# Two streams in place of four stretches, and copies of transposed rows on ScalarE, in a two-layer sequence kernel

### Which function is being tuned?

```python
# layer 0, of every batch
mx = layernorm(x) * (1 + sc_msa) + s_msa
i, f = bitlinear(mx, wi, ni), sigmoid(bitlinear(mx, wf, nf))
o = scan(silu(i) * (1 - f), f)                      # h[t] = f[t] * h[t-1] + i[t]
o = rmsnorm(o, gn) * silu(bitlinear(mx, wg, ng))
x = x + g_msa * bitlinear(o, wo, no_)
m = layernorm(x) * (1 + sc_mlp) + s_mlp
gate, y = split(bitlinear(m, wm1, nm1))
x = x + g_mlp * bitlinear(silu(gate) * y, wm2, nm2)
# layer 1, of every batch
xm = modulate(layernorm(x), sh_msa, sc_msa)
q, k, v = xm @ Wq + bq, xm @ Wk + bk, xm @ Wv + bv  # 16 heads of 16
x = x + g_msa * (softmax(q @ k.T / 16) @ v @ Wo + bo)
xm2 = modulate(layernorm(x), sh_mlp, sc_mlp)
x = x + g_mlp * (gelu(xm2 @ W1 + b1) @ W2 + b2)
```

### Which lines change?

The five copies `take_qT` of each batch are taken out of VectorE's generator and put into ScalarE's, as activations with Copy: the first three behind the four sums of squares, the others behind the later sums. On each engine, two generators now run over the whole program: `evens` (layer 0 of batches 0, 2, 3, then layer 1 of batch 3) and `odds` (layer 0 of batch 1, then layer 1 of batches 0, 1, 2). One string of digits per engine merges them. VectorE's and GpSimd's steps between layers become steps of a stream, and GpSimd's fill of `b1_["Va"]` waits for the last reads of layer 0 itself. In the streams of TensorE, VectorE and ScalarE `constants_ready(...)` is called without `yield from`; as it is a generator, that issues no wait. The order of the transfers on SyncE stays.

```diff
-FIRST = {
...
-LAST = {
-    "tensor": "1011011011001100011011110010100001010011100010001010101010101010011010101010101010011000100010001100"
...
+ORDER = {
+    "tensor": "0001000100101000000001111010111011100111111100000011111100000000000201111001101121211011021000110100"
...
-            def take_qT(v, job, n, b):
-                l0.wait_filled(v, job, b)
-                v.tensor_copy(qT[:, n, :, :].rearrange("p c l -> p (c l)"), half_int(job)).then_inc(l0.freed(job), 1)
+            def take_qT(act, job, n, b):
+                l0.wait_filled(act, job, b)
+                act.activation(qT[:, n, :, :].rearrange("p c l -> p (c l)"), half_int(job), ACT.Copy).then_inc(l0.freed(job), 1)
...
-                take_qT(v, "qT0", 0, b)
...
                     mean_square(act, t, mx[:, t, :], D, ss[:, t:t + 1]).then_inc(ss_set, 1)
 
+                for n in range(3):
+                    yield
+                    take_qT(act, f"qT{n}", n, b)
...
+                yield
+                take_qT(act, "qTo", 0, b)
...
+                yield
+                take_qT(act, "qTm", 1, b)
...
+        def constants_ready(engine):
+
+            engine.wait_ge(consts_in, N_CONSTS)
+            engine.wait_ge(pool_consts, POOL_CONSTS)
+            yield
...
-            in_turn(a0["tensor"](pe, 0), a1["tensor"](pe, 0), vectors_tensor(pe), order=FIRST["tensor"])
-            pe.wait_ge(consts_in, N_CONSTS)
-            pe.wait_ge(pool_consts, POOL_CONSTS)
-            in_turn(a0["tensor"](pe, 1), b0["tensor"](pe, 0), order=SECOND["tensor"])
-            in_turn(a0["tensor"](pe, 2), b0["tensor"](pe, 1), order=THIRD["tensor"])
-            in_turn(b0["tensor"](pe, 2), b1_["tensor"](pe, 0), order=LAST["tensor"])
+
+            def evens_tensor():
+                for b in range(3):
+                    yield from a0["tensor"](pe, b)
+                    yield
+                yield from b1_["tensor"](pe, 0)
+
+            def odds_tensor():
+                yield from a1["tensor"](pe, 0)
+                yield
+                constants_ready(pe)
+                for b in range(3):
+                    yield from b0["tensor"](pe, b)
+                    yield
+
+            in_turn(evens_tensor(), odds_tensor(), vectors_tensor(pe), order=ORDER["tensor"])
...
+            def evens_pool():
+                for b, batch in enumerate((0, 2, 3)):
+                    yield from a0["pool"](pool, b, batch)
+                    yield
+                for job in ("mo2", "hT3", "mo3"):
+                    a0["l0"].wait_read(pool, job, 2)
+                pool.memset(b1_["Va"][:, :, :, DH:], 1.0).then_inc(b1_["ones_set"], 1)
+                yield
+                yield from b1_["pool"](pool, 0, 3)
```

More of the change, by code:

```diff
@@ L638 @@
-LAST = {
-    "tensor": "1011011011001100011011110010100001010011100010001010101010101010011010101010101010011000100010001100"
[L640 to L643, removed]
+ORDER = {
+    "tensor": "0001000100101000000001111010111011100111111100000011111100000000000201111001101121211011021000110100"
+              "1111011011010101111111111110010011111001110110010000101001100011111101111001111111111110110010110011"
+              "1111111111111000000000010101011001001110000100110110111000111111111111000011101100100000001100000011"
+              "1111110110111111111100100100111111111111111111100001000100010100111100001000111000111110011111110010"
+              "1011001001001100110000110011011011010110100111010111011100011111101001110101010110011010000101101101"
+              "001110110100101010010011011000000010000111111010010010110101010100100000",
+    "vector": "0000110111010101010101201010010100100000210101010101011001000111121010111200001001001010010010101010"
+              "1010101010102010010101010001121012101011010100000101101020111011000210101010101010101101011011112111"
+              "0011011011101021010101010100101011010101101010011011111001000101111001011100111010000000000000000010"
+              "0000000100000000100000001011110000001010101000001010000000000000000000000000000000000000000000000000"
+              "1001011100100010111111110000101100010000000000000000000010000000000010000000001000000000010000111100"
+              "0000001011010000010010000000000000000000000000000000000101011001010010101001100001001011110111010111"
+              "1110110110000110000001100",
+    "scalar": "0000111100102000011100100001111211110000201111100002000111100011100101100111011011001001110111111110"
+              "0010101101011101000101110000111111011111110000000000011100111011000011001010111110000110000111110000"
+              "1110000111101111111111000011110000001000001010111111101000110010101101010101101110101111010101010101"
+              "01010101010101101010000100001111100111000000",
+    "pool": "0000101111010001101011000011110000011010101010110011011201010000100011111011210111100010100000000000"
+            "110000000000000000000000001110001010000000000000000000001100000000000000011100001101100",
@@ L1052, in layer0_vector @@
                 yield
-                take_qT(v, "qT0", 0, b)
-                yield
                 yield from quantise(v, seq, 2, 0, b)
[L1056 to L1060, removed]
                 yield
@@ L1120, in layer0_vector @@
                 yield
-                take_qT(v, "qTo", 0, b)
-                yield
                 v.wait_ge(dq_set, 5 * b + 4)
@@ L1152, in layer0_vector @@
                 yield from quantise(v, seq, 4, 2, b)
-                yield
-                take_qT(v, "qTm", 1, b)
                 yield
@@ L2023, in _, with evens_vector, odds_vector, evens_scalar @@
                     v.nop().then_inc(lane["l0"].sems[s][1], 1)
[L2024 to L2031, removed]
+            def evens_vector():
+                for b in range(3):
+                    yield from a0["vector"](v, b)
+                    yield
+                constants_ready(v)
+                freed_a0(v)
+                yield
+                yield from b1_["vector"](v, 0, 3)
+            def odds_vector():
+                yield from a1["vector"](v, 0)
+                yield
+                constants_ready(v)
+                freed_a1(v)
+                yield
+                for b in range(3):
+                    yield from b0["vector"](v, b, b)
+                    yield
+            in_turn(evens_vector(), odds_vector(), vectors_vector(v), order=ORDER["vector"])
         @block.scalar
         def _(act):
[L2035 to L2040, removed]
+            def evens_scalar():
+                for b in range(3):
+                    yield from a0["scalar"](act, b)
+                    yield
+                yield from b1_["scalar"](act, 0)
+            def odds_scalar():
+                yield from a1["scalar"](act, 0)
+                yield
+                constants_ready(act)
+                for b in range(3):
+                    yield from b0["scalar"](act, b)
+                    yield
+            in_turn(evens_scalar(), odds_scalar(), vectors_scalar(act), order=ORDER["scalar"])
         @block.gpsimd
@@ L2049, in _, with odds_pool @@
             pool.wait_ge(pool_consts, len(epsilon))
[L2050 to L2056, removed]
+            def evens_pool():
+                for b, batch in enumerate((0, 2, 3)):
+                    yield from a0["pool"](pool, b, batch)
+                    yield
+                for job in ("mo2", "hT3", "mo3"):
+                    a0["l0"].wait_read(pool, job, 2)
+                pool.memset(b1_["Va"][:, :, :, DH:], 1.0).then_inc(b1_["ones_set"], 1)
+                yield
+                yield from b1_["pool"](pool, 0, 3)
+            def odds_pool():
+                yield from a1["pool"](pool, 0, 1)
+                yield
+                pool.wait_ge(consts_in, N_CONSTS)
+                for b in range(3):
+                    yield from b0["pool"](pool, b, b)
+                    yield
+            in_turn(evens_pool(), odds_pool(), constants_pool(pool), order=ORDER["pool"])
 def build(nc, ins, out):
```

### What does the profiler show before the change?

How to read it: one execution, slowest core, us unless ns; L and a number is a source line. 1 busy time by engine, 2 the same in 40 slices (tenths; PEclk the granted TensorE clock), 3 DMA queues, 4 the chain that set the end, 5 groups by cost and what they waited for, 6 DMA issues and landing times.

```text
span 739.0 us, 8176 instructions
## 1 busy us (share of the span) xinstructions
PE 477.3 (65%) x2757; PEld 265.0 (36%) x2770; DVE 479.7 (65%) x1119; ACT 324.9 (44%) x496; POOL 193.2 (26%) x230
## 2 busy tenths in 40 slices
PE   1222016335465568784996688869939678889996
PEld 1222015111124343223573432244725411146575
DVE  2788899988889786687578866893756600044202
ACT  2985324242331147862412387723005489932310
POOL 1020450234364720215237102260362000001100
PEclk9999999667787698997997889979969889998999
DMA  9990700040002100000004000000010000000001
GB/s 345 415 321 9 237 1 0 1 155 16 1 0 32 71 1 1 1 2 1 0 1 114 1 1 1 1 1 0 0 44 0 2 1 2 0 1 1 0 1 57
DMA packets 23952, 34.01 MB, mean 46 GB/s; under 512 B 8546, under 2 KB 20443, under 8 KB 23651
## 3 DMA queue, kind: packets, MB, share of 16 engines
q1 hardware_dynamic: 23864, 33.43, 13.6%
q10 hardware_dynamic: 42, 0.01, 0.0%
HBM read 31.29 MB, written 2.15 MB: 45 GB/s over the span
## 4 chain that ended last, share of the span: by engine, by line
PE 37%; DVE 26%; ACT 12%; issue 6%; POOL 6%; DMA 1%; SPq 1%; PEldq 0%; DVEq 0%; POOLq 0%; ACTq 0%
PE banks L1628 8%; ACT b_arena L1813 7%; PE banks L1616 6%; PE banks L1471 5%; ACT a_arena L1813 3%; PE banks L1450 2%; PE banks L1550 2%; PE banks L1460 2%; PE banks L974 2%; PE banks L1538 2%; PE banks L1597 1%; PE banks L863 1%; PE banks L882 1%; DVE a_arena L1034 1%; POOL a_arena L1346 1%
## 5 line engine op out<-in xcount | busy, mean ns | idle before, releaser
L1813 ACT ACTIVATE b_arena<-banks 128x1024 f32<-128x1024 f32 x96 | 97.0, 1085 | 10.0 <-PE banks L1538 9.8
L839 ACT ACTIVATE junk<-a_arena 128x256 bf16<-128x256 f32 (+1 forms) x48 | 27.2, 570 | 88.0 <-DVE a_arena L1012 69.1
L863 PE MATMUL banks<-ident_bf,a_arena 128*128 128x128 bf16 x120 | 17.0, 281 | 62.1 <-DVE a_arena L1034 62.1
L1538 PE MATMUL banks<-b_arena 64*128 64x512 f16 x192 | 39.3, 415 | 22.7 <-ACT b_arena L1813 14.5
L1550 PE MATMUL banks<-b_arena 128*32 128x512 f32 x384 | 51.9, 618 | 1.7 <-ACT b_arena L1813 1.4
L1628 PE MATMUL banks<-W,b_arena 128*128 128x256 f32 x192 | 44.0, 380 | 0.1
L1616 PE MATMUL banks<-b_arena,W 128*128 128x512 f32 x96 | 43.5, 601 | 0.0
L1739 DVE COPY b_arena<-banks 128x512 f32<-128x512 f32 x12 | 8.3, 689 | 51.5 <-PE banks L1550 51.5
L1387 POOL TENSOR_TENSOR a_arena<-a_arena 128x1024 f32<-128x1024 f32 x12 | 29.1, 2428 | 45.9 <-DVE a_arena L1206 38.4
L1813 ACT ACTIVATE a_arena<-banks 128x1024 f32<-128x1024 f32 x32 | 36.2, 1130 | 8.8 <-PE banks L1538 8.8
L1827 ACT ACTIVATE b_arena<-banks,b 128x512 f32<-128x512 f32 x24 | 15.3, 683 | 54.6 <-PE banks L1616 54.6
(11 more groups left out here) (363 smaller groups left out, 1246.8 us busy)
## 6 DMA issues: line engine op xcount, KB each, us to landing
big<-in_L_cond_wa SPq DMA_DIRECT2D x6, 1536.0 KB, 20.2
a_arena<-params_scratch SPq DMA_DIRECT2D x3, 768.0 KB, 4.9
W<-in_L_cond_wm SPq DMA_DIRECT2D x1, 2048.0 KB, 15.3
W<-in_L_cond_W SPq DMA_DIRECT2D x2, 1024.0 KB, 7.7
a_arena<-in_L_cond_wa SPq DMA_DIRECT2D x1, 1792.0 KB, 8.9
a_arena<-in_L_cond_wa SPq DMA_DIRECT2D x1, 1536.0 KB, 14.4
a_arena<-in_x SPq DMA_DIRECT2D x3, 512.0 KB, 4.2
b_arena<-in_L_cond_Wc SPq DMA_DIRECT2D x1, 1536.0 KB
```

What stands on the lines that cost most here:

```text
L839: return act.activation(junk[:, t * D:t * D + src.shape[-1]], src, ACT.Square, scale=width ** -0.5, accum_out=to)
L863: last = pe.transpose(dst[:, c, t * P:(t + 1) * P], low_halves(U[:, U_OF[n], t, c * P:(c + 1) * P]), ident_bf)
L1538: last = pe.matmul(pair(job)[:, e, :], Kst[rows, GH // 2 * g + p, k * P:(k + 1) * P], Qst[rows, GH // 2 * g + p, :], start=True, stop=True)
L1813: act.activation(Pr[:, n % 2, j, :, :], pair(job), ACT.Exp).then_inc(l1.freed(job), 1)
```

### What were the times without the change?

| | before |
|---|---|
| median of 3 runs | 742.3 us |
| the profiled execution, its own time | 740.77 us |
| its span in the profile | 739.0 us |
| mean granted TensorE clock | 0.883 |
| PE busy (TensorE matmul) | 477.3 us, 65% |
| DVE busy (VectorE) | 479.7 us, 65% |
| ACT busy (ScalarE) | 324.9 us, 44% |
| POOL busy (GpSimd) | 193.2 us, 26% |
| chain of waits that ended last | PE 37%, DVE 26%, ACT 12%, POOL 6% |

### Did it help?

Faster: a run takes 1.8% less time than it did.

After the change the kernel takes 728.06 us (median; 726.46 to 728.74), beside 742.13 us before: a ratio of 0.9821, 95% interval 0.9803 to 0.9838. The profiled execution took 726.46 us, its span is 724.7 us, the mean granted TensorE clock 0.888.

The account below looks back on a forecast made before the run. After the first 75 us each stretch's queues were taken as the bound: VectorE's in the first, TensorE in the last, waits between both in the mixed ones. Gains of 7 + 9 + 6 = 22 us gave 720 us, range 700 to 746 us.

Parts of the forecast that it names:

- The sum: Whole kernel: 7 us from copies, 9 us and 6 us from seams, 22 us in all, so 720 us.
- About 7 us: First stretch, two layers 0, bound by VectorE: ten copies leaving VectorE at 0.69 us each take off about 7 us.
- Nothing for the other ten copies: Where VectorE has gaps: 3 us credited, less 3 us for slower copies on the chain, so no gain.
- 9 us at the last seam: Last seam, TensorE idle 12.81 us: with streams batch 2 need not wait and TensorE keeps other work, 9 us gained.
- 6 us at the two earlier ones: Two earlier seams: VectorE freer and layer 1 begun beside the tail of a layer 0, 3 us gained each.
- The last stretch should otherwise keep its length.: Last stretch, bound by TensorE, busy 164.03 of 204 us: the same matmuls remain, so its length stays.
- The rival: ScalarE: ten copies queued behind exponentials delay layer 0 by 3.5 us each, 35 us, so 755 us; slower given 0.20.
- The price of a copy on ScalarE: ScalarE: 1024 elements from PSUM estimated at about 1.0 us, from 1.877 us for 2048.

### Why the time fell, and where the prediction was right and wrong

The main cause is the new order of the steps in the first stretch, where layer 0 of two batches runs side by side. With that order alone, and every copy left on VectorE, the kernel took 732.17 us beside 740.9 us for the one before: 8.7 us less. VectorE's idle time in the stretch fell from 17.2 to 9.2 us with nearly the same work, and its listed waits for TensorE's results from 8.1 to 2.4 us, at a granted TensorE clock of 0.79 for 0.80; the two batches run closer together, 12.2 us apart at one point of layer 0 where it was 34.8 us. That this nearness is what spares the waits is a reading of the traces and was not tested by itself.

The copies on ScalarE add to it, but only under the new order. All the times, with the ratio to the kernel before and its interval:

| orders | copies on VectorE | copies on ScalarE |
|---|---|---|
| old everywhere | 742.13 us | 745.55 us, 1.0044 (1.0027 to 1.0060) |
| new in the first stretch alone | 732.17 us, 0.9875 (0.9849 to 0.9901) | 728.75 us, 0.9821 (0.9804 to 0.9837) |
| new everywhere | 733.01 us, 0.9886 (0.9862 to 0.9910) | 728.06 us, 0.9821 (0.9803 to 0.9838) |

In the third row the left field is the changed kernel with the copies put back on VectorE, the right one the change itself. In the second row the copies on ScalarE are those of the first stretch.

Point by point:

- **The sum.** 22 us were forecast and 720 us; 14.1 us came (742.13 to 728.06 us). The time lies in the range of 700 to 746 us and on the side that was held likeliest, but the sum was made of other terms than the measured gain: 15 of the 22 us were to come from the streams, which gave nothing, and the main cause is not among the terms. That the time fell as forecast is in good part luck.
- **"About 7 us" for the copies in the stretch that VectorE bounds.** The place was right, and the size held only under the new order, at half: with the new order of that stretch, its ten copies on ScalarE shortened it from 155.6 to 152.0 us, 3.6 us, while VectorE's busy time fell by 4.5 us (146.44 to 141.91 us). With the old order the same move made the kernel 0.44% slower, since VectorE's idle time in that stretch grew from 17.2 to 23.8 us. The step that failed is the inference from a busy engine (144.74 of 162 us) to a time that falls with its work. Work taken off is time won only where the next step on that engine is ready.
- **Nothing for the other ten copies.** This term was too small. With the new orders everywhere and all copies on VectorE the part behind the first stretch took 494.6 us, with all of them on ScalarE 491.6 us, where it was 495.0 us before: about 3 us, by one trace of each kernel.
- **9 us at the last seam and 6 us at the two earlier ones, by the streams.** This failed. With the four stretches and their common waits put back under the same order of instructions the kernel took 725.42 us, no slower than the streams. The new strings never take a step of one stretch ahead of the stretch before it on any engine, so the streams leave the order as the stretches have it, and that could have been read from the strings before the result. At the last seam, the border between the third and the fourth stretch, TensorE is idle for 7.42 and 4.31 us where it was for 12.81 us, 1.1 us of the 9: the gates' transfer no longer holds batch 2, but batch 3 still waits for it. The two mixed stretches (layer 0 of one batch beside layer 1 of another) did become 2.6 and 3.4 us shorter, near the 3 us each of the forecast, but not by the streams: with the four stretches put back they take 144.1 and 143.6 us, where they took 145.7 and 147.0 us before.
- **What the prediction left out:** the new order inside the first stretch, the largest term. The prediction has no term for the orders apart from the streams.
- **"The last stretch should otherwise keep its length."** Nearly: 204.9 us for 202.3 us. With the old orders from the second stretch on it stays 202.3 us. So of the 6.0 us that the two mixed stretches gained in the trace (145.7 and 147.0 us to 143.1 and 143.6 us) 2.6 us were given back there. That the kernel with the first stretch alone as after the change measures the same ratio as the whole change, 0.9821, is partly chance: that stretch takes 152.0 us there and 154.2 us in the trace of the changed kernel, which hides what the later stretches won. With the four stretches put back under the new orders it takes 151.8 us, and the kernel 725.42 us.
- **The rival: copies queued behind exponentials, 755 us.** It did not come about. ScalarE was idle ahead of thirteen of the twenty copies, for 56.0 us in total, until TensorE's transposes came, and none of the ten copies that run beside the exponentials started more than 0.7 us behind its transposes. The kernel did become slower where the copies moved without the orders, but there it was VectorE that waited, for products and for tanh.
- **The price of a copy on ScalarE**, put at about 1.0 us, was right: 1.02 us. The Trainium skill, "ScalarE: Activation LUTs", section "What ACT_TABLE_LOAD costs", gives 186 ns and 0.833 ns per element for an activation with immediate scale and bias. By these figures of the Trainium skill 1024 elements come to 1.04 us as an estimate, and the trace agrees with its 1.02 us.

The Trainium skill, "Perfetto Trace Analysis", section "Optimizing Scalar/DVE Operations", says that where VectorE is saturated, moving some work to ScalarE may make sense. The runs show both sides of its "may": 0.44% slower with the old order, and 732.17 to 728.75 us with the new one, two runs on different chips, each with its own ratio to before.

### What carries over to other kernels?

Where engines run fixed merged orders, read the idle time of the busiest engine in its stretch beside its busy time: here 17 of 165 us were waits, and the order took away 8 us of them without removing an instruction. Here moving work to another engine paid only once the order let the relieved engine's next step be ready (0.44% slower without it); change the two together, and test each alone. Before crediting a change of structure with removing a barrier, check whether the new order ever crosses it.

### What did the runs show of the hardware that was not expected?

The changed kernel and the one with its four stretches put back run the same order of instructions on every engine, and in the first stretch the profiles show 154.2 us beside 151.8 us. The granted TensorE clock of that stretch was 0.79 in the first and 0.81 in the second, and TensorE was busy 73.61 and 70.50 us. The first stretch of the kernel with the streams taken out:

```profile
78.70:230.50 151.80, 70.50 (x382) 37.77 (x382) 141.89 (x351) 57.58 (x126) 71.59 (x83) 0.81 0.17 49
```

VectorE's busy time is the same to 0.04 us, so the 2.4 us are waits. The traces show where they begin. Up to 122 us the two kernels run 0.2 us apart; then TensorE, after 2.6 us of idleness in both, transposes the same tile. First the changed kernel, then the other:

```profile
122.50 1.97 PE L914 MATMUL banks<-ident,a_arena 128*128 128x128 f32 x8 [2.58 <-DVE a_arena L1074]
122.00:126.00 4.00, 3.50 (x13) 2.40 (x14) 2.86 (x5) 1.63 (x8) 2.23 (x1) 0.57 0.00 0
```

```profile
122.30 1.24 PE L925 MATMUL banks<-ident,a_arena 128*128 128x128 f32 x8 [2.59 <-DVE a_arena L1085]
122.00:126.00 4.00, 3.65 (x22) 2.02 (x22) 4.00 (x8) 2.64 (x10) 2.44 (x2) 1.00 0.00 0
```

At a granted clock of 0.57 the eight transposes take 1.97 us, at 1.00 they take 1.24 us, and VectorE is behind by 1.1 us more from there on. Shortly before the end of the stretch it happens again: two groups of eight products take 1.89 and 1.77 us in the changed kernel and 1.05 us each in the other. So here the lower clock came first and the waits followed. Why the clock fell sooner in the one is open. It need not be the streams: with the copies on VectorE and the new order, the first stretch took 155.7 us with the streams and 155.6 us without.
